# First rows by transposes of spread copies, and even half-tiles stored from ScalarE's queue, in a recommender tower

**Profiler page.** The page is one execution under the profiler, slowest core; times in us unless marked ns, Lnnn a source line. Parts: engine busy times, 40 slices in busy tenths (PEclk is TensorE's granted clock), DMA queues, the critical chain, the costliest instruction groups (busy, mean ns, idle before and its releaser), DMA issues.

```text
span 1321.5 us, 14003 instructions
## 1 busy us (share of the span) xinstructions
PE 1181.7 (89%) x5048; PEld 372.8 (28%) x5048; DVE 1115.9 (84%) x533; ACT 844.0 (64%) x887; POOL 918.6 (70%) x582
## 2 busy tenths in 40 slices
PE   0697989999898989999899999999899999999998
PEld 0222222323222222223222223222222222222343
DVE  0077979999899989999899989999799989999810
ACT  0266748685767757686757767686657767687432
POOL 7766887787877878777787877787787778544200
PEclk9998998999999999999899999999899999999999
DMA  2424354362436354363536354452535354543100
GB/s 48 149 86 128 137 167 163 105 225 88 151 108 185 141 178 151 112 217 88 157 106 184 137 180 149 144 189 85 183 107 159 134 182 148 173 153 104 39 7 1
DMA packets 85554, 176.65 MB, mean 134 GB/s; under 512 B 17800, under 2 KB 64648, under 8 KB 69340
## 3 DMA queue, kind: packets, MB, share of 16 engines
q1 hardware_dynamic: 69100, 171.52, 37.6%
q0 software_dynamic: 16384, 4.23, 3.7%
HBM read 156.28 MB, written 19.41 MB: 133 GB/s over the span
## 4 chain that ended last, share of the span: by engine, by line
PE 34%; DVE 24%; DMA 20%; issue 11%; SPq 6%; POOL 3%; ACT 2%; DVEq 0%; ACTq 0%
PE acc L499 27%; DVE slot L409 22%; DMA rep_a<-rows_dram 11%; DMA rep_b<-rows_dram 5%; SPq L247 3%; POOL emb L345 3%; SPq L217 2%; DMA rows_dram<-x0t 2%; DVE z L419 2%; PE s_ps L594 1%; PE tr L477 1%; ACT x0t L613 1%; DMA emb<-in_tbl,ids_sb 1%; PE x_ps L492 1%; PE tr L594 1%
## 5 line engine op out<-in xcount | busy, mean ns | idle before, releaser
L499 PE MATMUL acc<-slot,w_sb 128*64 128x512 f32 x3840 | 889.3, 607 | 64.1 <-DVE slot L409 64.1
L345 POOL DMA_INDIRECT emb<-in_tbl,ids_sb x512 | 485.6, 948 | 152.4 <-issue 147.3
L499 PEld LDWEIGHTS acc<-slot,w_sb 128*64 128x64 f32 x3840 | 262.1, 139 | 675.4 <-issue 423.5
L366 POOL TENSOR_TENSOR pool_prod<-s_sb,rep_b 128x4096 f32<-128x4096 f32 x32 | 286.7, 8960 | 112.5 <-PE acc L499 87.1
L409 DVE TENSOR_TENSOR slot<-x_ps,rep_a 128x2048 f32<-128x2048 f32 x128 | 286.8, 2283 | 19.9 <-ACT x_ps L684 19.8
L409 DVE TENSOR_TENSOR slot<-x_ps,rep_b 128x2048 f32<-128x2048 f32 x128 | 286.7, 2281 | 0.0
L675 ACT ACTIVATE s_sb<-x_sb 32x1024 f32<-32x1024 f32 x256 | 270.1, 1055 | 4.2
L409 DVE TENSOR_TENSOR slot<-s_ps,rep_a 128x2048 f32<-128x2048 f32 x98 | 220.9, 2282 | 59.1 <-ACT rep_a L626 58.5
L409 DVE TENSOR_TENSOR slot<-tr,rep_a 128x2048 f32<-128x2048 f32 x62 | 140.3, 2286 | 57.5 <-DMA rep_a<-rows_dram 53.1
L366 POOL TENSOR_TENSOR pool_prod<-s_sb,rep_a 128x2048 f32<-128x2048 f32 x32 | 146.7, 4584 | 58.4 <-issue 50.2
L499 PE MATMUL acc<-pool_prod,w_sb 128*64 128x512 f32 x768 | 177.4, 597 | 2.3 <-POOL pool_prod L366 2.3
(11 more groups left out here) (65 smaller groups left out, 279.6 us busy)
## 6 DMA issues: line engine op xcount, KB each, us to landing
rep_b<-rows_dram SPq DMA_DIRECT2D x64, 1024.0 KB, 6.6
rep_a<-rows_dram SPq DMA_DIRECT2D x62, 1024.0 KB, 9.2
rows_dram<-x0t SPq DMA_DIRECT2D x128, 128.0 KB, 3.2
emb<-in_tbl,ids_sb POOLq DMA_INDIRECT x512
partner<-rows_dram SPq DMA_DIRECT2D x60, 96.0 KB
partner<-rows_dram SPq DMA_DIRECT2D x30, 128.0 KB
partner<-rows_dram SPq DMA_DIRECT2D x60, 64.0 KB
partner<-rows_dram SPq DMA_DIRECT2D x60, 32.0 KB
```

Of the source, the lines that this page charges most:

```text
L345: nc.gpsimd.indirect_dma_start(emb[i % 2][:, m, :], None, tables[m][:, :], bass.IndirectOffsetOnAxis(ap=ids_sb[:, i % IDS, m:m + 1], axis= ...
L366: nc.gpsimd.tensor_tensor(pool_prod[layer][:, :, :, :], s_sb[layer][:, :, :].unsqueeze(2).broadcast_to([P, 2, n, CH]), rep_tiles(s, t, n), ...
L499: last = nc.tensor.matmul(bank[H * c:H * c + H, :], weight, moving[:, c, :], start=start, stop=stop)
```

**Old kernel.**

| | before |
|---|---|
| median of 3 runs | 1322.67 us (1317.65 to 1324.1) |
| profiled execution | 1323.28 us |
| its span | 1321.5 us |
| PE busy | 1181.7 us (89%) |
| DVE busy | 1115.9 us (84%) |
| POOL busy | 918.6 us (70%) |
| ACT busy | 844.0 us (64%) |
| mean DMA rate | 134 GB/s |

**Task.**

```python
def _L0_rec_ref(embeddings, W0, W1, W2):      # B, M, D = 2048, 32, 16; 64 outputs a layer
    x0 = embeddings
    xk = x0
    outs = []
    for W in (W0, W1, W2):
        xk = relu(einsum('bmd,bhd,mhk->bkd', x0, xk, W))
        outs.append(sum(xk, axis=2))
    return concatenate(outs, axis=1)
e = stack([tbl_0[ids[:, 0]], ..., tbl_31[ids[:, 31]]], axis=1)
z = _L0_rec_ref(e, W0, W1, W2).reshape(B, -1)
h = concatenate([z, dense_ctx], axis=1)
h = maximum(h @ W_top1 + b_top1, 0.0)
h = maximum(h @ W_top2 + b_top2, 0.0)
y = h @ W_top3
```

**Modification.** The turn in layer 2 moves one slot forward, except in step 2. For every tile from the fourth on, the even half is stored by ScalarE, right behind its copy to `x0t`; SyncE waits for that store, loads `rep_a` and then the partner, in 16 loads of one block of eight rows each in place of seven. The first step's windows and the first two partners come from transposes of copies of `emb` spread out by VectorE and ScalarE; the picking matrices and the fields are gone.

```diff
-TURN_IN_SECOND = {s: (s // 2 + 1, 5 if s == 2 else 3) for s in range(2, STEPS - 2, 2)}
+TURN_IN_SECOND = {s: (s // 2 + 1, 5 if s == 2 else 2) for s in range(2, STEPS - 2, 2)}
...
+SINGLE_BLOCKS = tuple((g, i, i + 1, int(i >= g)) for g in range(P // QUAD) for i in range(QUAD // FB))
+PATTERN_COPIES = 3 * (P // QUAD) - 1
...
+        def spread_partner(copy, h, gs):
+            of = emb[0][:, :, h:D:2]
+            to = partner_e[h].rearrange("p (g i u e) -> p g i u e", g=P // QUAD, i=QUAD // FB, u=FB)
+            for g in gs:
+                if g:
+                    copy(to[:, g, 0:g, :, :].rearrange("p i u e -> p (i u) e"), of[:, 0:FB * g, :])\
+                        .then_inc(partner_spread[h], 1)
+                by_block = of[:, FB * g:M, :].rearrange("p (i u) e -> p i u e", u=FB)
+                copy(to[:, g, g:, 1:FB, :], by_block[:, :, 0:FB - 1, :]).then_inc(partner_spread[h], 1)
+                copy(to[:, g, g:, 0, :], by_block[:, :, FB - 1, :]).then_inc(partner_spread[h], 1)
...
         # SyncE
-                for g, lo, hi, shift in PARTNER_BLOCKS:
+                for g, lo, hi, shift in SINGLE_BLOCKS:
                     sp.dma_start(partner[...], partner_rows(s, lo, hi, shift)).then_inc(partner_in, 16)
             def turned_rows(i):
-                store_rows(2 * i)
+                if i < 3:
+                    store_rows(2 * i)
                 sp.wait_ge(rows_stored[0], 16 * ROWS_DMAS * (i + 1))
-                load_partner(2 * i)
                 for g in range(len(GROUPS)):
                     load_a(2 * i, g)
+                load_partner(2 * i)
                 store_rows(2 * i + 1)
...
         # VectorE
-            dve.wait_ge(ident_made, 2)
-            nc.vector.tensor_copy(picks[...], ident[...])
-            ...
+            dve.wait_ge(gathered[0], 16 * M)
+            for n in range(QUAD // FB):
+                nc.vector.tensor_copy(by_row[:, 0:P, :]...[:, :, n, :, :], evens...).then_inc(rows_spread, 1)
+            nc.vector.tensor_copy(by_row[:, P:ROWS, :], evens[:, 0:FB, :]).then_inc(rows_spread, 1)
+            spread_partner(nc.vector.tensor_copy, 1, range(P // QUAD))
...
         # TensorE
-            def pick(half, at, banks):
-                for c in range(2):
-                    last = nc.tensor.matmul(banks[c], picks[:, at:at + P], fields[half][:, c, :],
-                                            start=True, stop=True)
+            def turn_rows(of, at, banks):
+                for k in range(half_d):
+                    last = nc.tensor.transpose(banks[k // DC][:, P * (k % DC):P * (k % DC + 1)],
+                                               of[:, at * half_d + k:(at + P - 1) * half_d + k + 1:half_d], ident[:, :])
                 return last
...
-            turn_fields(0, [x_ps[:, c, :] for c in range(2)])
             transpose(0, 0)
...
+            pe.wait_ge(rows_spread, M // FB + 1)
+            for t in range(2):
+                turn_rows(rows_e, t, tile_banks[t]).then_inc(tile_shown, 1)
+            pe.wait_ge(partner_spread[0], PATTERN_COPIES)
+            turn_rows(partner_e[0], 0, halves(s_ps)).then_inc(partner_shown, 1)
+            for t in range(2, A_TILES):
+                pe.wait_ge(rep_a_in[0][0], 8 * (t - 1))
+                turn_rows(rows_e, t, tile_banks[t]).then_inc(tile_shown, 1)
+            pe.wait_ge(partner_spread[1], PATTERN_COPIES)
             pe.wait_ge(x0t_ready, 1)
+            turn_rows(partner_e[1], 0, halves(tr)).then_inc(partner_shown, 1)
...
         # ScalarE
+            def store_even_rows(i):
+                act.wait_ge(partner_in, partner_total[2 * i - DRAM_STEPS])
+                act.wait_ge(x0t_ready, i + 1)
+                ...
+                for n in range(QUAD // FB):
+                    act.dma_start(bass.AP(tensor=rows_dram.tensor, ...), x0t[:, 0, :, :])\
+                        .then_inc(rows_stored[0], 16)
+                act.dma_start(bass.AP(tensor=rows_dram.tensor, ...), x0t[:, 0, 0, :]).then_inc(rows_stored[0], 16)
...
-            keep_fields(0, [x_ps[:, c, :] for c in range(2)])
+            act.wait_ge(gathered[0], 16 * M)
+            spread_partner(lambda to, of: nc.scalar.activation(to, of, ACT.Copy), 0, (0, 1))
             take_x0t(0)
-            square(0)
+            spread_partner(lambda to, of: nc.scalar.activation(to, of, ACT.Copy), 0, (2, 3))
             keep_tile(0)
             keep_tile(1)
-            keep_fields(1, acc)
+            square(0)
             keep_tile(2)
             keep_tile(3)
             square(1)
...
                     keep_x(1, s + 1)
                     if s in TURN_IN_SECOND and s > 2:
                         take_x0t(TURN_IN_SECOND[s][0])
+                        store_even_rows(TURN_IN_SECOND[s][0])
                         show_x(1, s + 1, (2, s - 1))
```

More of the change, by code:

```diff
@@ L70 @@
                        for lo, hi, shift in ((0, g, 0), (g, P // QUAD, 1)) if lo < hi)
-PICKS = ROWS + P
+SINGLE_BLOCKS = tuple((g, i, i + 1, int(i >= g)) for g in range(P // QUAD) for i in range(QUAD // FB))
+PATTERN_COPIES = 3 * (P // QUAD) - 1
 SECOND_TILE_LEAD = 28
@@ L133, in cin, with halves @@
         partner_ps = [s_ps if s == 0 else tr for s in range(STEPS)]
[L134 to L138, removed]
+        partner_total = [16 * len(SINGLE_BLOCKS) * max(0, s - 1) for s in range(STEPS)]
+        half_d = D // 2
+        rows_e = flat[2][:, 0:ROWS * half_d]
+        partner_e = [flat[2][:, (ROWS + P * h) * half_d:(ROWS + P * (h + 1)) * half_d] for h in range(2)]
+        def halves(bank):
+            return [bank[:, c, :] for c in range(2)]
+        tile_banks = [halves(x_ps), [bank[:, :] for bank in acc]] * 2
         squares1 = relu2[0:M, :, :].rearrange("p b d -> p (b d)")[:, COLS:2 * COLS]\
@@ L148, in cin @@
         ident_made = sem("ident_made")
-        picks_made = sem("picks_made")
-        fields_turned = sem("fields_turned")
-        fields_kept = sem("fields_kept")
+        rows_spread = sem("rows_spread")
+        partner_spread = [sem(f"partner_spread{h}") for h in range(2)]
         tile_shown = sem("tile_shown")
@@ L229, in load_a @@
                 t, n = GROUPS[g]
-                if s >= NA:
+                if s == 2:
+                    sp.wait_ge(partner_shown, 2)
+                elif s >= NA:
                     sp.wait_ge(slot_full, x_slots_end(2, s - NA) + g + 1)
@@ L342, in gather @@
                 if i == 2:
-                    pool.wait_ge(fields_turned, 2)
+                    pool.wait_ge(rows_spread, M // FB + 1)
+                    for h in range(2):
+                        pool.wait_ge(partner_spread[h], PATTERN_COPIES)
                 for m in ms:
@@ L426, in sum2 @@
                 nc.vector.tensor_reduce(z2[:, :], relu2[:, :, :], AX.X, ALU.add).then_inc(z2_summed, 1)
-            def copy_pick(of, at, n):
-                nc.vector.tensor_copy(picks[:, of:of + n], ident[0:M, at:at + n]).then_inc(picks_made, 1)
-            dve.wait_ge(ident_made, 2)
[L433 to L442, removed]
+            dve.wait_ge(gathered[0], 16 * M)
+            evens = emb[0][:, :, 0:D:2]
+            by_row = rows_e.rearrange("p (r e) -> p r e", e=half_d)
+            for n in range(QUAD // FB):
+                nc.vector.tensor_copy(by_row[:, 0:P, :].rearrange("p (j n u) e -> p j n u e", n=QUAD // FB, u=FB)
+                                      [:, :, n, :, :],
+                                      evens.rearrange("p (j u) e -> p j u e", u=FB)).then_inc(rows_spread, 1)
+            nc.vector.tensor_copy(by_row[:, P:ROWS, :], evens[:, 0:FB, :]).then_inc(rows_spread, 1)
+            spread_partner(nc.vector.tensor_copy, 1, range(P // QUAD))
             dve.wait_ge(w0_in, 16 * 3)
@@ L543, in _ @@
             pe.wait_ge(ident_made, 2)
-            pe.wait_ge(gathered[0], 16 * M)
-            turn_fields(0, [x_ps[:, c, :] for c in range(2)])
             transpose(0, 0)
[L547 to L550, removed]
-            pe.wait_ge(x0t_ready, 1)
[L552 to L559, removed]
+            pe.wait_ge(rows_spread, M // FB + 1)
[7 more added lines that the diff above has]
+            pe.wait_ge(partner_spread[1], PATTERN_COPIES)
+            pe.wait_ge(x0t_ready, 1)
+            turn_rows(partner_e[1], 0, halves(tr)).then_inc(partner_shown, 1)
             pe.wait_ge(rep_a_in[0][1], 16)
@@ L614, in take_x0t @@
                     .then_inc(x0t_ready, 1)
[L616 to L620, removed]
             def keep_tile(t):
@@ L627, in keep_tile @@
                                          ACT.Copy).then_inc(rep_a_in[0][t // 2], 4)
+            def store_even_rows(i):
+                act.wait_ge(partner_in, partner_total[2 * i - DRAM_STEPS])
+                act.wait_ge(x0t_ready, i + 1)
+                at = 2 * i - DRAM_STEPS
+                for g in range(len(GROUPS)):
+                    act.wait_ge(rep_a_in[at % NA][g], 16 * (at // NA + 1))
+                    act.wait_ge(rep_b_in[at % NB_][g], 16 * (at // NB_ + 1))
```

(11 more changed lines are left out.)

**Forecast.** The prediction took VectorE to set the pace, idle mainly waiting for `rep_a`. About 1.9 us in each of 15 pairs, 28 us, plus 8 us at the start gave 36 us: 1287 us, between 1262 and 1314.

**Outcome.** About level: a run takes 0.32% less time than it did.

The changed kernel takes 1317.78 us (median of 20 runs, 1314.63 to 1320.99) against 1321.66 us before (median of 20, 1316.67 to 1326.19): a ratio of 0.9968, with a 95% interval from 0.9956 to 0.9981. That is about 4 us, where 36 were forecast. The two profiled executions lie 6.2 us apart, the medians 3.9; a single profile is to be read with an uncertainty of a few microseconds.

What follows compares the result with a forecast made beforehand.

Steps and rivals of the forecast that it cites:

- The start: Before layer 0: eight transposes replace each group of four picks; gain near 8 us, capped by GpSimd's gathers of the second tile.
- the pairs: In each of 15 pairs of steps, VectorE's wait before the `tr` products shrinks: net about 1.9 us each, 28 us.
- estimated 2.2 us a group: At the start, six groups of transposes at about 2.2 us each after 46 us, ending near 61.
- The turn one slot earlier: In a pair, TensorE turns the tile about 2 us earlier, on the path to the `rep_a` loads.
- about 7 us sooner: Landing of `rep_a` in a pair: earlier turn, about 2 us, plus 4.7 us of partner-load issue taken out of its path.
- 3.4 us sooner: VectorE's start on the `tr` products in a pair: near 639.3 instead of 642.75, after partner loads, copy and square.
- Partner loads behind the `rep_a` loads: In SyncE's queue: 4.7 us of issue leaves the `rep_a` path; sixteen partner loads end last, landing near 637.
- Five stores on ScalarE: Stores of about 0.62 us each ahead of the copy into `x_ps`; that copy, awaited by VectorE, comes 1 to 1.5 us later.
- 57.5 us of wait to win: VectorE's total idle time before the `tr` products, once per pair, nearly all ended by the load of `rep_a`.
- The way to the other side: Stores delay `x_ps` by 3 us, partner loads land late: 15 times 2.5 us lost less 8 gained, 1352 us; slower at 0.11.

**Why the prediction was wrong.**

It forecast 1287 us, 8 us from the start (the first rows by transposes) and 28 from 15 pairs of steps; 1317.78 us were measured. The start was right, the pairs were not. The main cause: the turn (the transposing of a tile), moved one slot forward, puts the stores of the rows on top of a 2 MB load of `rep_b` that did not move. `rep_b` and `rep_a` are windows of rows that VectorE multiplies with; `rep_a` and the partner data are loaded from the rows that these stores bring to DRAM, and the products of `tr` need both. The rows then land no sooner but later: with the new start, 10.39 us after the issue of `rep_b` with the turn moved and 9.65 without, and a pair takes 74.07 us in place of 73.06. This alone costs 12 to 13 us, somewhat more than the new start gives. By medians measured together: 1319.63 before, less 10.4 for the new start (1309.25), plus 12.8 for the earlier turn (1322.01), less 4.3 for the order of the loads (1317.67). The whole change, with the stores on ScalarE besides, took 1317.78 beside a kernel before of 1321.66.

- **The start, 8 us.** Right in the gain. The second tile's copy came 7.6 us earlier (94.23 for 101.81), and the kernel with only the new start took 1309.25 us. The transposes took less than the estimated 2.2 us a group (1.9 us at first, then 1.05), so that layer 0 began at 53.49 and not near 61 (46 and six times 2.2 would have been 59); but, as forecast, GpSimd's gathers of the second tile cap the gain: TensorE then waits 7.18 us for GpSimd.
- **The turn one slot earlier, about 2 us, and `rep_a` "about 7 us sooner".** This is the step that failed. It took the time by which the stores are issued earlier for the time by which the rows land earlier, and put the load of `rep_b` in front of them at nothing. From the issue of `rep_b` the rows landed after 9.95 us before and after 10.09 us in the changed kernel, though the turn came 1.7 us earlier; the products of `tr`, forecast 3.4 us sooner, began after 24.58 in place of 24.81. With the start and the earlier turn alone the kernel took 1322.01 us, against 1309.25 without that turn. With the turn and the stores put back together, but the new order of the loads kept, it took 1305.78 us, against 1317.67 with the stores alone put back. With the load in front cut to 64 of 1024 columns, so that products use stale values, the rows landed 3.3 us sooner and the kernel with the earlier turn fell from 1322.01 to 1280.86 us. In the traces the stores' packets begin as the load's run out, with the old turn and with the new; with the earlier turn and the new start alone, the load's last packet ends 8.2 us after its issue in place of 7.3.
- **Partner loads behind the `rep_a` loads.** About right. The prediction saw that the sixteen partner loads then end last, which left 1.4 of its 3.4 us to the order of the loads. From the landing of the rows to the `tr` products it took 14.8 us with seven partner loads first and 13.4 with `rep_a` first, both with the early turn and the stores on SyncE: 1.3 us. What it did not see is that a part returns as a wait at later `x_ps` products, as ScalarE's work behind the partner's copy becomes the longer path. In time the order of the loads gave 4.3 us with the early turn and, between two chips, 3.5 with the late one.
- **Five stores on ScalarE, 1 to 1.5 us a pair.** Too small: the issues took 4.4 us with the gaps, not 3.1, and VectorE waited about 3.3 us for the copy of `x` in place of 0.82. But this wait is not the loss. Where the copy was put ahead of the stores it vanished, the wait at the `tr` products took its place, and the time fell by 2.8 us only (1314.96); with the stores back on SyncE it was the same as with the change (1317.67). Two waits in series on one path must not be added: the later one shrinks as the earlier one grows.
- **57.5 us of wait to win, and 15 pairs.** Too large a base: 18.6 us of it stood at the first two turns, which the change leaves as they are, and the 13 pairs that it touches had 37.5 us, 2.9 a pair, where the prediction read 4.77 in one.
- **The way to the other side**, 1352 us by ScalarE's stores and late partner loads, did not come about as a time, though both its conditions nearly did: the copy of `x` came late, and the `tr` products began only 0.2 us sooner than before. But it counted both as losses, and on one path they were not: a pair took 73.63 us, before 73.68.

By the Trainium skill, page "DMA: Bandwidth & Descriptors", section "Issuing engines are not separate DMA queues", transfers started by the scalar, sync or gpsimd engine run on the same 16 DMA engines and interleave. The traces agree that another queue is no way around the load: behind it the rows took 10.39 us from SyncE's queue and 10.09 from ScalarE's, measured from the issue of `rep_b`.

Open is why pairs of the kernel with only the new start were 0.6 us shorter in its profile than those of the kernel before, whose code they share; the spread between executions accounts for a part. Also open is how the stores, issued earlier, make the load in front of them end later.

**What to carry to other kernels.**

Before a transfer is moved forward, look at what the DMA engines are doing at the new moment: if a large load is issued just ahead of it from another point of the order, the transfer may end only behind that load, as the row stores did here, and later than if it had waited (10.39 us after the load's issue, against 9.65). When a wait is taken away, read the next wait on the same path before counting the gain; VectorE's idle time per pair hardly changed here (3.90 us and 4.12), it only stood in another place. And take the mean over all instances that the change touches, not one instance.

**What the runs showed of the hardware.**

A store of five transfers behind two 1 MB loads landed 4.3 us after its last issue when the loads were issued 2.4 us ahead of its first, 2.0 us after it when they were issued 4.1 us ahead, and 1.35 us after it when the loads were cut to a sixteenth. Its 512-byte packets began, on the mean of 13 pairs, 7.0, 6.3 and 3.7 us after the issue of the loads. The loads, for their part, ended at 8.2 us with the stores issued early and at 7.3 with them issued late. With the copy of `x` put ahead of ScalarE's five stores, which need not wait for it, the stores were issued while the copy ran (613.04, with the copy from 612.99 to 614.02), so that the five issues held ScalarE up for 2.92 us there and for 4.40 us where the copy stood behind them.
